# Mixer bias added by VectorE into four banks, its rows stored by ScalarE; expert rows fetched one tile sooner

### Which function is being tuned?

```python
xn = _layernorm(x)
x = x + gnn(xn, node_type, edges, ...) + mix(xn)
x = x + ffn(_layernorm(x))

def mix(x):                 # q, k after elu + 1, 8 heads of 32
    kv = einsum('blhd,blhe->bhde', k, v); k_sum = sum(k, axis=1)
    out = einsum('blhd,bhde->blhe', q, kv) / (einsum('blhd,bhd->blh', q, k_sum) + 1e-6)
    return out @ wo + bo    # bo is the bias of this case

def ffn(x):                 # 16 experts, the best 2 for each node
    topk_w = softmax(top_k(x @ gate_w + gate_b, 2))
    h = relu(x @ w1[e] + b1[e]); expert_out = h @ w2[e] + b2[e]
    return layernorm(x + sum(topk_w * expert_out)) * gamma + beta
```

### Which lines change?

There are three parts.

1. The mixer's way out: PE writes block b into one of four banks, `psM[b % 4]`, and waits for the block four back instead of two back. DVE, not ACT and POOL, takes it: one addition of bank and bias straight into `mo[b % 4]`. ACT, not SP, issues the store. The copies by ACT and the additions by POOL are gone.
2. `finish`: the four broadcasts of segment ends are issued by ACT instead of SP.
3. `experts`: on POOL the fetch of tile t + 4 stands ahead of the scatter of tile t, where it stood behind it.

```diff
+        psM = psK + psE
@@ prepare, SP
-            for b in range(NB):
-                sp.wait_ge(s_mob, b + 1)
-                sp.dma_start(mix_d[b * P:(b + 1) * P, :], mo[b % 4]).then_inc(s_mout[b % 4], 16)
@@ prepare, POOL
-            for b in range(NB):
-                pool.wait_ge(s_mo, b + 1)
-                nc.gpsimd.tensor_tensor(mo[b % 4], mo[b % 4], mbr[:, 2, :], ALU.add).then_inc(s_mob, 1)
@@ prepare, ACT
-            def mixed(b):
-                act.wait_ge(s_ops, b + 1)
-                wait(act, s_mout[b % 4], 16 * (b // 4))
-                nc.scalar.copy(mo[b % 4], psK[b % 2][:, 0:D]).then_inc(s_mo, 1)
+            def mix_store(b):
+                act.wait_ge(s_mo, b + 1)
+                act.dma_start(mix_d[b * P:(b + 1) * P, :], mo[b % 4]).then_inc(s_mout[b % 4], 16)
@@ prepare, DVE, at the end of each round
+                if t >= 0:
+                    for b in range(4 * t, 4 * t + queried(t) // P):
+                        dve.wait_ge(s_ops, b + 1)
+                        wait(dve, s_mout[b % 4], 16 * (b // 4))
+                        nc.vector.tensor_tensor(mo[b % 4], psM[b % 4][:, 0:D], mbr[:, 2, :], ALU.add).then_inc(s_mo, 1)
@@ prepare, PE
-                        wait(pe, s_mo, b - 1)
+                        wait(pe, s_mo, b - 3)
@@ finish, SP
-                for k in range(2):
-                    sp.dma_start(ends[d * HEADS:(d + 1) * HEADS, k, :],
-                                 f2_d[...].broadcast_to([HEADS, R2])).then_inc(s_ends, 16)
@@ finish, ACT, ahead of all else
+            for d in range(DIRS):
+                for k in range(2):
+                    act.dma_start(ends[d * HEADS:(d + 1) * HEADS, k, :],
+                                  f2_d[...].broadcast_to([HEADS, R2])).then_inc(s_ends, 16)
@@ experts, POOL
             for t in range(NT):
+                if t + ROWS < NT:
+                    fetch(t + ROWS)
                 pool.wait_ge(s_ycopy, t + 1)
                 pool.indirect_dma_start(out=back_d, ...).then_inc(s_store[t % ROWS], 16)
-                if t + ROWS < NT:
-                    fetch(t + ROWS)
```

More of the change, by code:

```diff
@@ L460, in prepare @@
         s_mo = sem("s_mo")
-        s_mob = sem("s_mob")
         s_mout = [sem(f"s_mout{i}") for i in range(4)]
@@ L771, in _ @@
                     never_zero(t + 1)
-                if t >= 0:
-                    mixed(4 * t)
                 if t + 2 < QT:
@@ L776, in _ @@
                 if t >= 0:
-                    for j in range(1, queried(t) // P):
-                        mixed(4 * t + j)
+                    for j in range(queried(t) // P):
+                        mix_store(4 * t + j)
         @block.vector
@@ L1319, in _ @@
                         b = t * 4 + j
-                        wait(pe, s_mo, b - 1)
+                        wait(pe, s_mo, b - 3)
                         for m in range(2):
-                            mm = nc.tensor.matmul(psK[b % 2][:, 0:D], qt[t % 2][:, m, j * P:(j + 1) * P], kw[:, m, :], start=m == 0, stop=m == 1)
+                            mm = nc.tensor.matmul(psM[b % 4][:, 0:D], qt[t % 2][:, m, j * P:(j + 1) * P], kw[:, m, :], start=m == 0, stop=m == 1)
                         mm.then_inc(s_ops, 1)
@@ L2075, in _ @@
                 sp.dma_start(part[:, d, :, :], part_d[d * KROWS:d * KROWS + R2, :].rearrange("(t p) c -> p t c", p=P)).then_inc(s_part[d], 16)
-                for k in range(2):
-                    sp.dma_start(ends[d * HEADS:(d + 1) * HEADS, k, :],
-                                 f2_d[d * R2 + k:d * R2 + k + R2].rearrange("(o n) -> o n", o=1).broadcast_to([HEADS, R2])).then_inc(s_ends, 16)
             sp.dma_start(gw[:, :, :], a["L0_ffn_gate_w"].rearrange("(c p) e -> p c e", p=P)).then_inc(s_small, 16)
@@ L2156, in _ @@
         def _(act):
+            for d in range(DIRS):
+                for k in range(2):
+                    act.dma_start(ends[d * HEADS:(d + 1) * HEADS, k, :],
+                                  f2_d[d * R2 + k:d * R2 + k + R2].rearrange("(o n) -> o n", o=1).broadcast_to([HEADS, R2])).then_inc(s_ends, 16)
             for k in range(CUTS):
```

### Where does the old version spend its time?

One profiled execution on the slowest core, in us unless ns is written; L12 is line 12 of the kernel. 1 busy time (PEld: TensorE's weight loads), 2 busy tenths in 40 slices (PEclk: granted clock), 3 DMA queues, 4 the chain that ended last, 5 costly groups with the idle time before them and its releaser, 6 DMA issues. The chain is left out here.

```text
span 5216.6 us, 64395 instructions
## 1 busy us (share of the span) xinstructions
PE 3396.0 (65%) x18356; PEld 2371.0 (45%) x18356; DVE 3610.3 (69%) x7834; ACT 2037.3 (39%) x4439; POOL 3295.9 (63%) x3156
## 2 busy tenths in 40 slices
PE   5756888874046566666566666666666999565883
PEld 5623444432024344444344444444444777444773
DVE  8976878764038777777787777778775777676114
ACT  6633444421015555544555555555551222022222
POOL 0077777777747777777777777777774555142332
PEclk7555777767566767666666766676667999775997
DMA  6057999900047766666766666666677998384564
GB/s 162 27 174 221 306 306 304 253 20 3 3 157 203 212 200 184 193 198 196 214 189 184 185 185 191 185 191 187 185 180 244 320 320 304 94 264 147 186 184 151
DMA packets 585991, 992.91 MB, mean 190 GB/s; under 512 B 140695, under 2 KB 381016, under 8 KB 585629
## 3 DMA queue, kind: packets, MB, share of 16 engines
q0 software_dynamic: 151824, 411.87, 26.4%
q1 hardware_dynamic: 337476, 329.34, 21.9%
q10 hardware_dynamic: 96345, 247.59, 14.6%
HBM read 612.82 MB, written 375.69 MB: 189 GB/s over the span
## 5 line engine op out<-in xcount | busy, mean ns | idle before, releaser
L633 POOL DMA_INDIRECT records<-stage,pos x806 | 884.3, 1097 | 507.9 <-DVE stage L903 263.4
L1525 POOL DMA_INDIRECT messages<-stg_a,rec_a x904 | 929.8, 1029 | 275.4 <-issue 249.8
L1517 POOL DMA_INDIRECT kv_a<-kvq_rows,rec_a x904 | 906.7, 1003 | 287.8 <-issue 275.1
L1675 PE MATMUL psA_a<-pay_a,oh_a 128*128 128x260 f32 (+1 forms) x1808 | 841.2, 644 | 0.6 <-ACT wout_a L1546 0.6
L1675 PEld LDWEIGHTS psA_a<-pay_a,oh_a 128*128 128x128 f32 x1808 | 557.2, 323 | 137.6 <-issue 1.3
L1617 DVE TENSOR_TENSOR prod_a<-kv_a,q1s_a 128x896 f32<-128x896 f32 x226 | 247.6, 1096 | 455.1 <-ACT kv_a L1569 452.6
L1668 PE MATMUL small_a<-ident,top_a 5*128 5x5 f32 x226 | 58.7, 260 | 661.9 <-DVE top_a L1646 661.9
L1777 POOL DMA_INDIRECT part_rows<-wout_b,spot x226 | 264.0, 1168 | 242.9 <-ACT wout_b L1803 213.5
L1569 ACT ACTIVATE kv_a<-fr_a 128x128 f32<-128x128 f32 x226 | 69.8, 309 | 815.8 <-DMA kv_a<-kvq_rows,rec_a 815.7
L1668 PEld LDWEIGHTS small_a<-ident,top_a 5*128 5x128 f32 x226 | 38.9, 172 | 710.1 <-DVE top_a L1646 710.1
L686 ACT ACTIVATE rings<-psE 128x512 bf16<-128x512 f32 x496 | 229.7, 516 | 298.7 <-PE psE L1157 295.4
(11 more groups left out here) (498 smaller groups left out, 8777.6 us busy)
## 6 DMA issues: line engine op xcount, KB each, us to landing
messages<-zimg ACTq DMA_DIRECT2D x56, 2080.0 KB
msg_b<-messages ACTq DMA_DIRECT2D x56, 2080.0 KB, 11.3
win_a<-kvq_rows SPq DMA_DIRECT2D x226, 236.0 KB, 3.7
WA<-in_L_ffn_w_dram SPq DMA_DIRECT2D x66, 512.0 KB, 4.7
part_rows<-wout_a SPq DMA_DIRECT2D x226, 132.5 KB, 2.4
rings<-lo_keys SPq DMA_DIRECT2D x124, 208.0 KB
kv_a<-kvq_rows,rec_a POOLq DMA_INDIRECT x904, 4.6
messages<-stg_a,rec_a POOLq DMA_INDIRECT x904, 2.8
```

What stands on the lines that cost most here:

```text
L633: pool.indirect_dma_start(out=rec_d, out_offset=bass.IndirectOffsetOnAxis(ap=pos1[:, t:t + 1], axis=0), in_=stage[:, t, :], in_offset=None ...
L1517: pool.indirect_dma_start(out=kv[u][:, j, :], out_offset=None, in_=kvq_d, in_offset=bass.IndirectOffsetOnAxis(ap=at[:, j, 4:5], axis=0)).t ...
L1525: pool.indirect_dma_start(out=msg_d, out_offset=bass.IndirectOffsetOnAxis(ap=at[:, j, 5:6], axis=0), in_=stg[t % 4][:, j, :], in_offset=No ...
L1675: mm = nc.tensor.matmul(psA[:, 0:n], oh[t % 2][:, :], pay[t % 2][:, j, 0:n], start=j == 0, stop=j == W - 1)
```

### How long did it take before?

| what | value |
|---|---|
| median of 3 runs | 5222.51 us (5218.79 to 5228.35) |
| the profiled execution, its own time | 5218.37 us |
| its span in the profile | 5216.6 us |
| PE busy | 3396.0 us (65%) |
| DVE busy | 3610.3 us (69%) |
| POOL busy | 3295.9 us (63%) |
| ACT busy | 2037.3 us (39%) |

### Did it help?

The kernel now needs 2.8% less time.

The changed kernel takes 5079.35 us, median of 4 runs (5072.41 to 5087.61), against 5225.43 us for the kernel before in the same session: ratio 0.9722, 95% interval 0.9701 to 0.9743.

What follows compares the result with a forecast made beforehand. Bounds: the mixer's late rounds in prepare, loads sharing DMA flow with broadcasts in finish, a two-tile fetch ring in experts. 62.4 + 2 + 64 = 128.4 off 5218.4 gives 5090; with 4.1 for the median, 5094 us, range 5080 to 5126.

Steps and rivals of the forecast that it cites:

- Mixer, 62.4 us forecast: End of prepare: the block would end with gathered rows landed at 1474.7 instead of mixer rows at 1537.1, gaining 62.4 us.
- the 1385: In prepare, the mixer's rounds of 20 us would end near 1385 us, 80 us before POOL's last gather.
- What follows, 1544.47 - 1537.1 = 7.4 us of barrier and clearing, stays: End of prepare: the 7.4 us between the last store's landing and the next block would remain unchanged.
- Ends, 2 us gained forecast: Head of finish: moving the segment-end broadcasts from SP to ACT would gain 2 us; bounds 1.7 lost to 7.15 gained.
- near the lower price: Head of finish: the gain was set at 2 us, near the 1.7 us of lost flow, not SP's 7.15 us stall.
- Expert rows, 64 us forecast: Loop of experts: a tile would take 3.90 us instead of 4.89, gaining 64 us; bounds 45 and 69.
- The ring: Loop of experts: the row fetch cycle of 9.55 us would span three tiles instead of two, 3.18 us each, so PE binds.
- occasional miss: Loop of experts: allowance for which 3.90 us a tile was taken, against PE's own bound of 3.85.
- Weights late (1): Rival, loop of experts: weights bind despite 1.1 us slack, 4.2 to 4.6 us a tile, time 5113 to 5139; chance 0.11.
- POOL slowed (2): Rival, prepare: DVE's and ACT's work beside the scatter slows POOL by about 13 us, time 5107; chance 0.04.
- Another ring (3): Rival, loop of experts: a different two-tile ring limits it, so the fetch edit gains nothing, time 5158; chance 0.04.
- Slower (4): Rival, prepare: the mixer's new way out outlasts POOL; at 15 us a block the time is about 5238; chance 0.02.

Runs made afterwards that it cites:

- e5: e1 with the mixer stores back on SP, behind the stores of gathered rows; 5198.9 us, ratio 0.9963 to the kernel before.
- e4: The changed kernel with the four broadcasts of segment ends back on SP; 5076.4 us, ratio 0.9728 to the kernel before.
- e2: The kernel before with only the four broadcasts of segment ends moved to ACT; 5222.51 us, ratio 1.0008.
- e8: e4 with the four broadcasts on SP behind both large loads; 5067.6 us, ratio 0.9708 to the kernel before.
- e7: The kernel before with five row buffers instead of four, the fetch still behind the scatter; 5141.54 us, ratio 0.9854.
- e9: The changed kernel with two buffers of expert weights and bias rows instead of three; 5205.93 us, ratio 0.9984 to the kernel before.
- e3: The kernel before with only the expert row fetch moved ahead of the scatter; 5138.69 us, ratio 0.9837.
- e11: The changed kernel measured again, unaltered; 5068.47 us, ratio 0.9724 to the kernel before.
- e1: The kernel before with only the mixer's edits; 5156.6 us, ratio 0.9871.
- e6: e1 with two banks instead of four and DVE's additions ahead of its next query feature; 5144.19 us, one run.

### Why was the prediction right?

**Mixer, 62.4 us forecast, 68.9 measured.** The cause was right: the mixer stood still behind POOL's scatter and gathers and behind the gathered rows on SP, of which e5 shows the second by putting the stores back, and the mixer fits under POOL's scatter, with rounds of 12.4 to 16.1 us and its last store at 1320, sooner than the 1385 that I had reckoned with. The step that was off is "What follows, 1544.47 - 1537.1 = 7.4 us of barrier and clearing, stays". Of it only 1.6 or 1.7 us is the barrier; 5.6 was POOL's drain behind its late additions, and 1.2 of that is left with the additions gone. After the change 1475.6 - 1472.7 = 2.9 us follow SP's arrival, 4.5 less. The other 2 us are the landing of the last gathered rows, 1470.3 to 1472.7, where I had taken the median of 4.4.

**Ends, 2 us gained forecast, 2.5 lost.** This step failed in its sign. I wrote "near the lower price" of a move that saves what the broadcasts take from the flow, and kept the loss of 1.7 only as a bound. The 1.7 us are what two broadcasts take from the flow wherever they are issued, so a move of the issue could not give them back. The move takes nothing off the DMA engines; it puts four broadcasts ahead of the second load where two had been, at 1.2 us each. That makes 2.4 us; the changed kernel lost 2.3 against e4 and e2 lost 2.9 against the kernel before, both beyond the bound of 1.7. e8 is the edit that gives the 2 us that I had booked. The median cannot show either.

**Expert rows, 64 us forecast, 76.0 measured.** The ring was right: no wait for rows is left, and e7 gives the same by another way. The term was mis-sized by the round: I took 3.90 us, with 3.83 as the bound, and it is 3.72. There was no occasional miss, for which I had added 0.05 us to the 3.85; and a round of PE without waits is shorter than the 3.85 of the earlier trace rows. In the rows above `second_layer` takes 1.89 us where the kernel before has 1.99, and that is nearly all of the 0.12. Why its matmuls are shorter no run tells; it is not the granted clock, which was 1.00 in the rounds of the earlier trace rows too. Over 65 tiles the two make 12 us.

**Sum.** 68.9 - 2.5 + 76.0 = 142.4, against 128.4. Both large terms were too small, by 6.5 and 12 us, and the ends' error of 4.5 us hid some of it. So the time came out 14.7 us below the forecast: the mechanisms of the two large terms hold, and their sizes were cautious.

**The rivals.** Weights late (1): no wait for them in the loop, but the margin was thinner than my 1.1 us. In the changed kernel they are issued at 4903.10, two rounds ahead of a `first_layer` near 4908.7, 5.6 us; e9 shows 5.0 to 5.4 from issue to start, which leaves 0.2 to 0.6 us, worked out and not measured. POOL slowed (2): 1.25 us a scatter, as before. Another ring (3): excluded by e3 and e7. Slower (4): the mixer ended 144 us before POOL's last gather, far from the point where it decides.

### What carries over to other kernels?

When one in-order queue serves two streams, the one behind stands still for the whole of the one ahead, and its producers stop as soon as its buffers are full: look for a wait of hundreds of microseconds for a store. For the end of a block read who arrives last at it, drains included, and not which transfer lands last. For a small transfer that others share the DMA engines with, ask what it goes ahead of; moving its issue to an idle engine can put it earlier than is good, and behind the large loads on the same queue was the better order in the trace here, though the whole time could not show it.

### What did the runs show of the hardware?

POOL's drain at the end of this block took 7.96 us behind a last addition and 8.54 to 9.84 us around a last indirect gather, in every profile, against 0.013 us on SP and 0.15 to 2.6 us on the others. Four broadcasts of a row to four partitions each, beside large loads, took the flow from 350 to between 154 and 201 GB/s for 6 us with the DMA share at or above 1, and each broadcast cost the stretch to the first scan 1.2 us (0, 4 and 8 of them). PE's matmuls of the second layer took 380 or 381 ns in the mean in the loops with hardly a wait (changed kernel, e3, e4, e7, e11) and 401 to 420 in those where PE waited for rows in every second round (before, e1, e2, e5, e6), in the rounds without a wait as well: 1.99 us for eight in each round of the earlier trace rows, 1.89 in the changed kernel, both at a granted clock of 1.00. e9's mean of 407 has another cause: between 4942 and 4971 five of six rounds took 1.89 us and the one at a granted clock of 0.69 took 2.58.
